# Decoder of two post-norm layers on eight cores: first scores of layer B in one row, `open_out` of tile 0 moved up, both rotary transpositions ahead of a product, a third expert in split F32R

## The chip, the cores and the metric

The kernel runs on all 8 cores of one Trainium2 chip. Each core does the whole network for 4 of the 32 sequences and talks to no other core. The metric is the device time of the slowest core, in microseconds (us). A profile is one execution on the slowest core; its times count from the start of that core's span. TensorE is PE in the rows (PEld are its weight loads), VectorE is DVE, ScalarE is ACT, GpSimd is POOL, SyncE is SP.

## The reference, cut to what matters

```python
x = _layernorm(x + linear_attention(x))                    # layer A
x = _layernorm(x + causal_attention(q=x, kv=ctx, Wo, bo))  # layer B
x = _layernorm(x + moe(x))                                 # layer C
x = _layernorm(x + rotary_causal_attention(x, Wo, bo))     # layer D
x = _layernorm(x + attention(q=x, kv=ctx, rel_bias, mask)) # layer E
x = _layernorm(x + last_expert(x) * router_prob(x))        # layer F

def moe(x):   # 2 shared experts, 4 routed, top 2, hidden width 512
    weights = softmax(x @ gate_w + gate_b)
    shared = (relu(x @ sw1 + sb1) @ sw2 + sb2).sum(axis=experts) / 2
    eo = relu(x @ rw1 + rb1) @ rw2 + rb2
    return shared + (top2(eo, weights)).sum(axis=experts)

def rope(Y):  # queries and keys of layer D
    return Y * cos + turned(Y) * sin
```

All attention layers have 16 heads of width 8; sequences are 64 long, the model width is 128, everything is float32.

## The kernel before, in words

A core's 4 sequences are 256 tokens, held as two tiles (t = 0, 1) of 128 tokens, two sequences each. Each engine has its instruction list written out by hand; an engine runs its list strictly in order, and semaphores hold it back. No scheduler decides anything, so the order of the code is the order of the work.

**An attention layer.** `project` makes the queries of a tile on TensorE into `ps_m`, `take_q` copies them on ScalarE. `scores` multiplies them with keys that were spread over heads by a 0/1 mask (`mask_keys_B`, `mask_keys`, `mask_turned_keys`), 8 heads at once, into the banks `ps_s`, where a causal mask or a bias already stands (`mask`, `seed`). VectorE takes the row maxima of both halves of the heads (`maximum`) and subtracts them (`shift`), ScalarE exponentiates (`exponentiate`), TensorE transposes the result (`turn_probs`, `turn_last_probs` for the last half of tile 1), ScalarE or VectorE copies it to SBUF (`take_probsT`), TensorE multiplies with the values (`attend`). VectorE divides by the sums (`divide_heads`), TensorE transposes (`turn_heads`), ScalarE copies (`take_headsT`). Then `open_out` starts the output sum `y_sum[t]` with the residual, turned back by a product with the identity (`xT_bias`, which GpSimd makes in `add_output_bias`, holds residual plus output bias), and `project_out` adds the heads' product. VectorE and ScalarE (or GpSimd) do the norm on that sum, and `turn_x` transposes the normed tile for the next layer. Tile 0 goes first; in TensorE's list its `open_out` stands right ahead of its `project_out`. Both `y_sum[t]` and the products of `attend` lie in the bank `ps_m[t]`.

**Feed-forward C.** Six experts in blocks of 128 hidden units. `hidden_half` and `hidden` make a block, `activate` is the ReLU on ScalarE, `output` multiplies a block, three blocks behind, into an accumulator. Experts 0 and 1 (the shared ones) run for each tile apart, experts 2, 3 and 4 for both tiles at once (256 columns), expert 5 again for each tile apart. For the experts in `SPLIT` the weights and the input are parted by VectorE into a rounded F32R value and its rest (`split_weight`, `split_input`), and a float32 product is put together from three F32R products. VectorE then adds the experts' sums, weighted by the gate, into `y_C`.

**Layer D** has rotary keys: `open_rotated` puts the bias rows, `project_rotated` the products of queries and keys, plain and turned; VectorE multiplies with cos and sin (`rope_products`) and adds (`rope_sum`). The first `KEYS_ACT` of 8 head masks of the keys are done by ScalarE (`mask_keys`), the rest by GpSimd (`mask_turned_keys`).

`keep_busy` issues bfloat16 products of zeros that nobody reads; they stand where TensorE would otherwise be idle.

Of the kernel before, what the change touches and what calls it, by code (L numbers as in the profile page):

```python
# [9 lines left out]
ALU = mybir.AluOpType  # L10
# [9 lines left out]
P = 128  # L20
# [25 lines left out]
EXPERT_COLS = 2 * F  # L46
KEYS_ACT, MASK_SPLIT = 4, 3
KEYS_B_ACT, KEYS_B_DVE = range(0, 6), range(6, 8)
# [57 lines left out]
def build(nc, x, xT_in, ctxT_in, pack_a, pack_b, pack_c, rows, w_experts, b2_rows, rel_table, key_mask, out):  # L106
    with ExitStack() as ctx:
# [70 lines left out]
        base_e = sb("base_e", [P, T, NR])  # L178
        w_hi, w_lo = (sb(n, [P, 2, F], F32R) for n in ("w_hi", "w_lo"))
        x_hi, x_lo = (sb(n, [P, N], F32R) for n in ("x_hi", "x_lo"))  # L180
# [92 lines left out]
        SHARED_SUM = NE + 2  # L273
        SPLIT = (NS + 1, NS + 2)
        SUMS = SHARED_SUM + NE
# [46 lines left out]
        def _(pe):  # L322
# [164 lines left out]
            def attend(lay, t, half):  # L487
                if (t, half) == (1, 1):
                    pe.wait_ge(s_probsT_early, lay.a + 1)
                else:  # L490
                    pe.wait_ge(s_probsT[half], lay.tile(t))
                if lay is not LAYER_D:
                    pe.wait_ge(s_vB if lay is LAYER_B else s_vE, 1)
                for i in range(half * PAIRS, (half + 1) * PAIRS):
                    if (t, half, i) == (1, 1, PAIRS + 2):
                        pe.wait_ge(s_probsT[1], lay.tile(1))
                    for b in range(BT):
                        mm = pe.matmul(ps_m[t][batch(b), i * 2 * HV:(i + 1) * 2 * HV], probsT[:, t, i, batch(b)],  # L498
                                       v_heads[lay.name][:, t * BT + b, i, :], start=True, stop=True)
                if half:  # L500
                    mm.then_inc(s_av, 1)
# [5 lines left out]
            def project_out(lay, t):  # L507
                pe.wait_ge(s_headsT, lay.tile(t))
                pe.matmul(y_sum[t], headsT[:, t, :], W(f"{lay.name}_wo"), start=False, stop=True).then_inc(s_y, 1)  # L509

            def open_out(lay, t):

                if lay is not LAYER_E:
                    pe.wait_ge(s_xT_bias, lay.tile(t))
                source = xT[:, lay.norm, :] if lay is LAYER_E else xT_bias
                pe.matmul(y_sum[t], source[:, tok(t)], ident, start=True, stop=False)

            def attention_body(lay, following=None):
# [9 lines left out]
                turn_last_probs(lay)  # L528
                open_out(lay, 0)
                project_out(lay, 0)  # L530
                attend(lay, 1, 0)
                attend(lay, 1, 1)
                if following:
                    pe.matmul(ps_s[1][1][:], nothing[:].broadcast_to([P, P]), nothing[:].broadcast_to([P, 512]),
                              start=True, stop=True).then_inc(s_marked, 1)
                    centre_gate()
                elif lay is LAYER_B:
                    turn_x(1, 0)
                else:
                    open_last(0)  # L540
# [9 lines left out]
                if following:  # L550
                    project(following, 0)
                    keep_busy(ps_t[0], 1)
                    scores(following, 0, 0)
                    scores(following, 0, 1)
                    turn_x(n, 1)
                    keep_busy(ps_t[0], 1)
                    project(following, 1)
                    keep_busy(ps_t[0], 1)
                    for half in range(HALVES):
                        scores(following, 1, half)  # L560
                else:
# [105 lines left out]
            def feed_forward_C():  # L667
# [19 lines left out]
                for j in range(TOGETHER, C_BLOCKS):  # L687
                    hidden_half(0, j, 1)
                    if j == C_BLOCKS - 2:
                        output(0, TOGETHER, 1)  # L690
                for j in range(TOGETHER + 1, C_BLOCKS):
                    output(0, j, 1)

# [34 lines left out]
            project(LAYER_B, 0)  # L728
            turn_x(0, 1)

            scores(LAYER_B, 0, 0)
            scores(LAYER_B, 0, 1)
            project(LAYER_B, 1)

            pe.wait_ge(s_vB, 1)
# [8 lines left out]

            turn_x(2, 0)
            open_rotated(0, 1)
            project_rotated(0, 0)
            project_rotated(0, 1)
            masks(LAYER_D, 0)
            open_rotated(1, 0)  # L750
            open_rotated(1, 1)
            turn_x(2, 1)
            project_rotated(1, 0)
# [15 lines left out]
        def _(act):  # L769
# [32 lines left out]

            def take_context_E():
                act.wait_ge(s_context_mm, 2)
                act.wait_ge(s_zeros, 2)
                take_values("E", ps_s[1][1], 0, BC, s_vE)
                act.copy(kT["E"][:], ps_s[1][1][:, N:2 * N]).then_inc(s_kT, 1)

# [36 lines left out]
            def mask_keys(t, some):  # L845

                act.wait_ge(s_rope_k, t + 1)
                for i in some:
                    last = act.activation(k_heads["D"][:, t * BT:(t + 1) * BT, i, :],  # L849
                                          qkT[:, t, 1, :].rearrange("p (b s) -> p b s", b=BT), ACT.Copy,  # L850
                                          scale=A("half_mask")[:, i:i + 1])
                if i == KEYS_ACT - 1:
                    last.then_inc(s_kh_act, 1)
# [91 lines left out]
            def feed_forward_C():  # L945
                for j in range(APART):
                    activate(0, j, t=1)
                take_gate()
                for j in range(APART, TOGETHER):
                    activate(0, j)  # L950
                for t in range(T):
                    for j in range(TOGETHER, C_BLOCKS):
                        if t and j == TOGETHER + 2:
                            deviation(2, 0)
# [14 lines left out]
            mask_keys_B(KEYS_B_ACT[5:])  # L969
            take_q(LAYER_B, 0)  # L970
            take_xT(0, 1)
            take_context_E()
            take_q(LAYER_B, 1)
# [4 lines left out]
            take_xT(2, 1)  # L978
            mask_keys(0, range(MASK_SPLIT, KEYS_ACT))
            mask_keys(1, range(0, KEYS_ACT))  # L980
            for t in range(T):
# [370 lines left out]
        def _(pool):  # L1352
# [39 lines left out]
            def mask_turned_keys(t):  # L1392

                shape = [P, BT, HH - KEYS_ACT, S]
                pool.wait_ge(s_rope_k, t + 1)
                pool.tensor_tensor(k_heads["D"][:, t * BT:(t + 1) * BT, KEYS_ACT:, :],
                                   qkT[:, t, 1, :].rearrange("p (b s) -> p b s", b=BT).unsqueeze(2).broadcast_to(shape),
                                   A("half_mask")[:, KEYS_ACT:].unsqueeze(1).unsqueeze(3).broadcast_to(shape), ALU.mult)\
                    .then_inc(s_kh_pool, 1)
# [146 lines left out]
```

## Time and profile before

| what | value |
|---|---|
| median of 3 runs | 87.63 us (87.05 to 87.64) |
| the profiled execution | 87.95 us, of which the span on the slowest core is 86.2 us |
| spans of the 8 cores | 84.4 to 86.2 us |
| busy time in the span | PE 75.6 us (88%), DVE 59.2 (69%), ACT 51.6 (60%), POOL 22.9 (27%) |
| mean granted clock of TensorE | 0.987 to 0.996 |

Busy shares are averages over very different stages: feed-forward C (about 26 to 49 us) has TensorE at work without a break, the attention layers (about 14 to 26, 49 to 65 and 65 to 77 us) hand a tile from engine to engine. So what counts is which wait ends last in each stage, and that is read from the chain of waits and the timelines below.

### The profile page before, as it was taken

The page shows a single profiled execution, that of the slowest core. Times are in us where ns is not written, and L with a number is a line of the kernel's source. Part 1 is how long each engine was busy: PE and PEld are TensorE (multiplying, and loading weights), DVE is VectorE, ACT ScalarE, POOL GpSimd, SP SyncE. Part 2 cuts the span into 40 slices and gives each one's busy share as a digit, 9 for nine tenths or more (in the row PEclk, how much of TensorE's full clock was granted, in tenths as well). Part 3 has the DMA queues.
Part 4 walks back from the last instruction along what each step waited for, and adds up shares of the span by engine and source line. Part 5 has one row for each costly group of instructions (what it writes and reads, how often), then busy time and mean ns, then how long its engine had stood idle before and what let it go on. Part 6 is the DMA issues. An engine that isn't in the chain of part 4 may idle for free.

```text
span 86.2 us, 1927 instructions; the slowest of 8 cores (84.4 to 86.2 us)
## 1 busy us (share of the span) xinstructions
PE 75.6 (88%) x702; PEld 58.4 (68%) x702; DVE 59.2 (69%) x168; ACT 51.6 (60%) x137; POOL 22.9 (27%) x32
## 2 busy tenths in 40 slices
PE   5899995969969999999999898889999899989910
PEld 2397653328749999999999796338773348879900
DVE  2213888698842899989506396998874998755770
ACT  4133666759438648756564524699856298837670
POOL 7310106400002029900000043699000000208820
PEclk9999999999999999999999999999999999999998
DMA  0889999999998100000000000000000000000002
GB/s 16 161 205 224 243 271 321 303 316 318 259 141 222 42 4 0 0 0 0 8 0 0 0 0 0 0 0 8 0 0 0 0 0 8 0 0 0 0 4 65
DMA packets 3197, 6.75 MB, mean 78 GB/s; under 512 B 370, under 2 KB 1779, under 8 KB 3188
## 3 DMA queue, kind: packets, MB, share of 16 engines
q1 hardware_dynamic: 2900, 6.44, 28.8%
q10 hardware_dynamic: 288, 0.20, 0.7%
q8 instruction: 5, 0.08, 0.4%
q14 instruction: 4, 0.03, 0.1%
HBM read 6.50 MB, written 0.13 MB: 77 GB/s over the span
## 4 chain that ended last, share of the span: by engine, by line
PE 55%; DVE 21%; ACT 11%; issue 4%; POOL 3%; DMA 3%; ACTq 0%
PE ps_s L643 7%; PE ps_m L498 5%; PE ps_s L609 5%; PE ps_m L643 4%; PE ps_s L457 4%; DMA row<-in_rows 3%; DVE row_max L1118 3%; ACT k_heads_D L849 3%; DVE stats L1058 2%; PE ps_t L471 2%; ACT probs L858 2%; PE ps_m L509 2%; PE ps_s L627 2%; PE ps_t L643 2%; POOL g_exp L1371 2%
## 5 line engine op out<-in xcount | busy, mean ns | idle before, releaser
L898 ACT ACTIVATE shifted<-ps_s,pc 128x128 f32<-128x128 f32 (+1 forms) x44 | 16.5, 395 | 8.9 <-PE ps_s L609 4.9
L1355 POOL TENSOR_TENSOR rstd<-var_eps,minus_half 128x1 f32<-128x1 f32 x6 | 3.4, 565 | 46.6 <-DVE var_eps L1066 46.6
L609 PE MATMUL ps_s<-xT,w_ff 128*128 128x128 f32 x64 | 11.3, 279 | 0.0
L609 PEld LDWEIGHTS ps_s<-xT,w_ff 128*128 128x128 f32 x64 | 9.1, 192 | 0.2 <-ACT shifted L898 0.2
L643 PE MATMUL ps_s<-w_ff,shifted 128*128 128x128 f32 x48 | 8.7, 282 | 0.0
L1118 DVE TENSOR_REDUCE row_max<-ps_s 128x16 f32<-128x1024 f32 x6 | 7.3, 1224 | 1.1 <-PE ps_s L457 0.9
L1132 DVE TENSOR_TENSOR shifted<-ps_s,row_max 128x512 f32<-128x512 f32 x12 | 7.7, 686 | 0.2
L643 PEld LDWEIGHTS ps_s<-w_ff,shifted 128*128 128x128 f32 x48 | 7.1, 191 | 0.2
L471 PEld LDWEIGHTS ps_t<-pa,probs 128*128 128x128 f32 x36 | 3.8, 140 | 4.5 <-ACT probs L858 4.3
L471 PE MATMUL ps_t<-pa,probs 128*128 128x128 f32 x36 | 5.7, 286 | 1.3 <-ACT probs L858 1.1
L858 ACT ACTIVATE probs<-shifted 128x512 f32<-128x512 f32 x9 | 5.5, 629 | 2.0 <-DVE shifted L1132 1.9
L1406 POOL TENSOR_TENSOR rel_keys<-rel,key_neg 128x1024 f32<-128x1024 f32 x2 | 4.7, 2382 | 3.6 <-issue 3.6
L643 PE MATMUL ps_t<-w_ff,shifted 128*128 128x128 f32 x32 | 5.2, 289 | 0.3 <-ACT shifted L898 0.3
L457 PE MATMUL ps_s<-k_heads_B,qT 64*64 64x512 f32 x32 | 4.7, 612 | 0.3
L849 ACT ACTIVATE k_heads_D<-qkT,pa 128x128 f32<-128x128 f32 x8 | 2.7, 393 | 3.7 <-DVE qkT L1113 3.7
L643 PE MATMUL ps_m<-w_ff,shifted 128*128 128x128 f32 x32 | 4.9, 274 | 0.0
L643 PEld LDWEIGHTS ps_t<-w_ff,shifted 128*128 128x128 f32 x32 | 4.3, 190 | 0.7 <-ACT shifted L898 0.6
L643 PEld LDWEIGHTS ps_m<-w_ff,shifted 128*128 128x128 f32 x32 | 4.3, 190 | 0.1
L326 PE MATMUL ps_s<-nothing 128*128 128x512 bf16 x7 | 3.1, 594 | 0.9 <-POOL nothing L1410 0.9
L1073 DVE TENSOR_SCALAR x_new<-ps_m,mean_var,rstd 128x128 f32<-128x128 f32 x6 | 2.4, 408 | 2.1 <-ACT rstd L824 1.3
L1058 DVE BATCH_NORM_STATS2 stats<-ps_m 128x6 f32<-128x128 f32 x6 | 1.8, 299 | 3.0 <-PE ps_m L509 2.8
L877 ACT COPY probsT<-ps_t 128x512 f32<-128x512 f32 x6 | 3.4, 585 | 0.5 <-PE ps_t L471 0.2
(210 smaller groups left out, 178.9 us busy)
## 6 DMA issues: line engine op xcount, KB each, us to landing
w_ff<-in_w_experts SPq DMA_DIRECT2D x7, 512.0 KB, 11.4
pc<-in_pack_c SPq DMA_DIRECT2D x1, 606.0 KB, 9.2
rel<-in_rel_table SPq DMA_DIRECT2D x2, 256.0 KB, 17.0
b<-in_b_rows SPq DMA_DIRECT2D x1, 448.0 KB, 17.2
pb<-in_pack_b SPq DMA_DIRECT2D x1, 289.5 KB, 4.7
pa<-in_pack_a SPq DMA_DIRECT2D x1, 140.0 KB, 3.6
pb<-in_pack_b SPq DMA_DIRECT2D x1, 128.5 KB, 3.8
xT<-in_xT SPq DMA_DIRECT2D x1, 128.0 KB, 2.8
```

What stands on the lines that cost most here:

```text
L457: mm = pe.matmul(ps_s[t][half][batch(b), :], q[rows_, batch(b)], k_heads[lay.name][rows_, t * BT + b, :, :], start=False, stop=True, skip_ ...
L471: mm = pe.transpose(ps_t[half][:, i * P:(i + 1) * P], probs[:, t, first:first + 2, :], ident)
L498: mm = pe.matmul(ps_m[t][batch(b), i * 2 * HV:(i + 1) * 2 * HV], probsT[:, t, i, batch(b)], v_heads[lay.name][:, t * BT + b, i, :], start= ...
L609: pe.matmul(h_bank[(mine - 1) % 3][:, tok(t)], w1(expert(f, j), j % FB), xT[:, 1 + 3 * f, tok(t)], start=True, stop=True).then_inc(s_mm1, 1)
L643: pe.matmul(acc_bank[group][t][:, t * D:(t + 1) * D], h[:, (f * C_BLOCKS + j) % RING, tok(t)], w2(e, j % FB), start=first and f == 0 and ( ...
L849: last = act.activation(k_heads["D"][:, t * BT:(t + 1) * BT, i, :], qkT[:, t, 1, :].rearrange("p (b s) -> p b s", b=BT), ACT.Copy, scale=A ...
L858: act.activation(probs[:, t, some, :], shifted[:, t, some, :], ACT.Exp, scale=HD**-0.5 if lay is not LAYER_E else 1.0).then_inc(s_exp, 1)
L898: act.activation(h[:, k % RING, some], bank_[:, some], ACT.Relu if f == 0 else ACT.Gelu, bias=W("C_b1" if f == 0 else "F_b1")[:, j:j + 1]) ...
L1058: dve.bn_stats(stats[:, t, :], y).then_inc(s_stats, 1)
L1118: dve.tensor_reduce(row_max[:, t, :], ps_s_tile[t][:].rearrange("p (h k) -> p h k", k=S), AX.X, ALU.max)\
L1132: dve.tensor_tensor(shifted[:, t, some, :], ps_s[t][half][:].rearrange("p (h k) -> p h k", k=S), row_max[:, t, some].unsqueeze(2).broadcas ...
L1406: pool.tensor_tensor(rel_keys[:, t, :, :], rel[:], key_neg[:, t, :].unsqueeze(1).broadcast_to([P, H, S]), ALU.add)\
```

## The change

- **Layer B, entry.** The transposition of tile 1 (`turn_x(0, 1)`) stood ahead of the scores of tile 0 in TensorE's list; now the scores of tile 0 come first, with one `keep_busy` ahead of them. On ScalarE the copies of layer E's values and keys (`take_context_E`, now two functions) move ahead of the copy of tile 1's transposition.
- **`open_out` of tile 0** moves up in layers B, D and E: in B behind `project(B, 1)`, in D to the head of the attention body, in E into the place of a `keep_busy` behind the transposition of tile 1. To leave it untouched in the bank, `attend` of tile 0 no longer opens its products with `start=True`.
- One more `keep_busy` in B's body, ahead of `turn_x(1, 0)`.
- **Feed-forward C.** `SPLIT` gets expert 2, so 4 more blocks are three F32R products; on ScalarE the gate's exponential goes behind the first of these blocks.
- **Into layer D.** `turn_x(2, 0)` moves ahead of the last `output` of tile 1, and ScalarE's `deviation(2, 0)` one activation later; `turn_x(2, 1)` moves ahead of the second `open_rotated` of tile 1. ScalarE does 2 instead of 3 key masks of tile 0 ahead of tile 1's copy, and 3 instead of 4 masks of tile 1; GpSimd does 5 instead of 4 of tile 1, and does `add_output_bias` ahead of them instead of behind.

The core of the diff:

```diff
-KEYS_ACT, MASK_SPLIT = 4, 3
+KEYS_ACT, MASK_SPLIT = (4, 3), 2
...
-        SPLIT = (NS + 1, NS + 2)
+        SPLIT = (NS, NS + 1, NS + 2)
...
                         mm = pe.matmul(ps_m[t][batch(b), i * 2 * HV:(i + 1) * 2 * HV], probsT[:, t, i, batch(b)],
-                                       v_heads[lay.name][:, t * BT + b, i, :], start=True, stop=True)
+                                       v_heads[lay.name][:, t * BT + b, i, :], start=t == 1, stop=True,
+                                       skip_group_check=True)
...
                 n = lay.norm + 1
+                if lay is LAYER_D:
+                    open_out(lay, 0)
                 turn_probs(lay, 0, 0)
...
                 turn_last_probs(lay)
-                open_out(lay, 0)
                 project_out(lay, 0)
...
                 elif lay is LAYER_B:
+                    keep_busy(ps_t[0], 1)
                     turn_x(1, 0)
...
                     turn_x(n, 1)
-                    keep_busy(ps_t[0], 1)
+                    open_out(following, 0)
                     project(following, 1)
...
-                for j in range(TOGETHER + 1, C_BLOCKS):
-                    output(0, j, 1)
+                output(0, TOGETHER + 1, 1)
+                output(0, TOGETHER + 2, 1)
+                turn_x(2, 0)
+                output(0, TOGETHER + 3, 1)
...
             project(LAYER_B, 0)
-            turn_x(0, 1)
-
+            keep_busy(ps_t[0], 1)
             scores(LAYER_B, 0, 0)
             scores(LAYER_B, 0, 1)
+            turn_x(0, 1)
             project(LAYER_B, 1)
+            open_out(LAYER_B, 0)
...
-            turn_x(2, 0)
             open_rotated(0, 1)
...
             open_rotated(1, 0)
+            turn_x(2, 1)
             open_rotated(1, 1)
-            turn_x(2, 1)
...
             for j in range(APART):
                     activate(0, j, t=1)
-                take_gate()
                 for j in range(APART, TOGETHER):
                     activate(0, j)
+                    if j == APART:
+                        take_gate()
...
-                        if t and j == TOGETHER + 2:
+                        if t and j == TOGETHER + 3:
                             deviation(2, 0)
...
+            take_values_E()
+            take_keys_E()
             take_xT(0, 1)
-            take_context_E()
             take_q(LAYER_B, 1)
...
-            for t in range(T):
-                mask_turned_keys(t)
+            mask_turned_keys(0)
             add_output_bias(LAYER_D)
+            mask_turned_keys(1)
```

TensorE's list at the entry of layer B, both kernels in one piece. `ps_m<-pa,x_new` is a `turn_x`, `ps_m<-xT,pb` a `project`, `ps_t<-nothing` a `keep_busy`, `ps_s<-k_heads_B,qT` the scores of a tile, `ps_m<-pa,xT_bias` an `open_out`:

```order
 L391 MATMUL ps_m<-pa,x_new 128x128
 L406 MATMUL ps_m<-xT,pb 128x128
+L326 MATMUL ps_t<-nothing 128x512
+L457 MATMUL ps_s<-k_heads_B,qT 64x512 x4
 L391 MATMUL ps_m<-pa,x_new 128x128
-L457 MATMUL ps_s<-k_heads_B,qT 64x512 x4
 L406 MATMUL ps_m<-xT,pb 128x128
+L518 MATMUL ps_m<-pa,xT_bias 128x128
 L396 MATMUL ps_s<-causal,id 128x512 x2
```

Tile 1's transposition has gone behind tile 0's scores, and tile 0's `open_out` stands among the masks of tile 1.

TensorE's list from the end of feed-forward C into layer D, before. `ps_t<-w_ff,shifted` are outputs of expert 5, `ps_t<-pa,x_new` is `turn_x(2, t)`, the `row` products are `open_rotated`, the `xT,pc` ones `project_rotated`:

```order
L643 MATMUL ps_t<-w_ff,shifted 128x128 x3
L391 MATMUL ps_t<-pa,x_new 128x128
L439 MATMUL ps_s<-row 128x128 x2
L416 MATMUL ps_m<-xT,pc 128x128 x2
L416 MATMUL ps_s<-xT,pc 128x128 x2
L396 MATMUL ps_s<-causal,id 128x512 x2
L439 MATMUL ps_m<-row 128x128 x2
L439 MATMUL ps_s<-row 128x128 x2
L391 MATMUL ps_t<-pa,x_new 128x128
```

The same stretch now:

```order
L647 MATMUL ps_t<-w_ff,shifted 128x128 x2
L391 MATMUL ps_t<-pa,x_new 128x128
L647 MATMUL ps_t<-w_ff,shifted 128x128
L439 MATMUL ps_s<-row 128x128 x2
L416 MATMUL ps_m<-xT,pc 128x128 x2
L416 MATMUL ps_s<-xT,pc 128x128 x2
L396 MATMUL ps_s<-causal,id 128x512 x2
L439 MATMUL ps_m<-row 128x128 x2
L391 MATMUL ps_t<-pa,x_new 128x128
L439 MATMUL ps_s<-row 128x128 x2
```

Each transposition stands one step earlier, so the last output and the last bias product now stand behind it.

GpSimd's list in layer D, before (`k_heads_D` are key masks of tiles 0 and 1, `xT_bias` the two halves of `add_output_bias`, `k_heads_B<-kT_E` layer E's key masks):

```order
L1355 TENSOR_TENSOR rstd<-var_eps,minus_half 128x1
L1396 TENSOR_TENSOR k_heads_D<-qkT,pa 128x2x256 x2
L1381 TENSOR_SCALAR xT_bias<-xT,pc 128x128 x2
L1387 TENSOR_TENSOR k_heads_B<-kT_E,pa 128x2048
L1355 TENSOR_TENSOR rstd<-var_eps,minus_half 128x1 x2
```

And now:

```order
L1366 TENSOR_TENSOR rstd<-var_eps,minus_half 128x1
L1407 TENSOR_TENSOR k_heads_D<-qkT,pa 128x2x256
L1392 TENSOR_SCALAR xT_bias<-xT,pc 128x128 x2
L1407 TENSOR_TENSOR k_heads_D<-qkT,pa 128x2x320
L1398 TENSOR_TENSOR k_heads_B<-kT_E,pa 128x2048
```

The biases stand between the two key masks, and the second mask has grown from 512 to 640 elements a partition.

## Rows read from the trace of the kernel before

**Rows 1.** the page: granted clock of TensorE, 40 slices, tenths

```profile
PEclk9999999999999999999999999999999999999998
```

**Rows 2.** timeline, entry of layer B: start, length (us) [idle before]

```profile
14.10 0.37 ACT L841 ACTIVATE qT<-ps_m,pb 128x128 f32<-128x128 f32 x1 [0.17 <-PE ps_m L406]
...
14.90 1.09 PE L457 MATMUL ps_s<-k_heads_B,qT 64*64 64x512 f32 x8
...
15.18 0.79 ACT L786 COPY v_heads_E<-ps_s 64x256 f32<-64x256 f32 x2
...
15.93 0.49 PE L406 MATMUL ps_m<-xT,pb 128*128 128x128 f32 x2
...
15.98 0.37 ACT L807 COPY kT_E<-ps_s 128x256 f32<-128x256 f32 x1
...
16.87 1.19 PE L457 MATMUL ps_s<-k_heads_B,qT 64*64 64x512 f32 x8
...
18.55 1.22 DVE L1118 TENSOR_REDUCE row_max<-ps_s 128x16 f32<-128x1024 f32 x1
```

**Rows 3.** timeline, layer B, around `project_out` of tile 0

```profile
22.38 0.37 ACT L887 ACTIVATE headsT<-ps_m,pb 128x128 f32<-128x128 f32 x1 [0.53 <-PE ps_m L505]
...
22.80 0.30 PEld L509 LDWEIGHTS ps_m<-pb,headsT 128*128 128x128 f32 x2
...
22.82 0.42 DVE L1150 COPY probsT<-ps_s 128x256 f32<-128x256 f32 x1 [0.17 <-PE ps_s L483]
```

**Rows 4.** chain of waits, feed-forward C: start, duration (us), step

```profile
33.99 0.43 PE ps_s L627 x2
...
37.63 0.12 PE ps_s L623
```

**Rows 5.** groups, VectorE, 28 to 43 us: busy, mean ns | idle

```profile
L1237 DVE TENSOR_TENSOR w_lo<-w_ff,w_hi 128x512 fp32r<-128x512 f32 x2 | 1.4, 692 | 0.1
...
L1235 DVE CAST w_hi<-w_ff 128x512 fp32r<-128x512 f32 x2 | 0.8, 419 | 0.0
```

**Rows 6.** timeline, feed-forward C, VectorE and GpSimd

```profile
31.33 0.29 DVE L1244 TENSOR_TENSOR x_lo<-xT,x_hi 128x128 fp32r<-128x128 f32 x1
...
31.76 4.73 POOL L1406 TENSOR_TENSOR rel_keys<-rel,key_neg 128x1024 f32<-128x1024 f32 x2 [3.63 <-issue]
...
31.98 2.30 DVE L1249 TENSOR_TENSOR b_sum<-b 128x128 f32<-128x128 f32 x1
...
45.28 0.61 DVE L1259 SCALAR_TENSOR_TENSOR y_C<-ps_s,g_weights,y_C 128x128 f32<-128x128 f32 x2 [2.20 <-PE ps_s L643]
```

**Rows 7.** timeline, from feed-forward C into layer D

```profile
48.28 0.75 PE L643 MATMUL ps_t<-w_ff,shifted 128*128 128x128 f32 x4 [0.25 <-ACT shifted L898]
...
51.09 0.34 DVE L1073 TENSOR_SCALAR x_new<-y_C,mean_var,rstd 128x128 f32<-128x128 f32 x1
...
51.21 0.99 ACT L849 ACTIVATE k_heads_D<-qkT,pa 128x128 f32<-128x128 f32 x3 [1.77 <-DVE qkT L1113]
...
52.12 0.27 ACT L828 COPY xT<-ps_t 128x128 f32<-128x128 f32 x1
```

**Rows 8.** timeline, layer D

```profile
51.80 0.69 DVE L1113 TENSOR_TENSOR qkT<-rotating 128x128 f32<-128x128 f32 x1
...
54.62 1.28 ACT L849 ACTIVATE k_heads_D<-qkT,pa 128x128 f32<-128x128 f32 x4 [1.94 <-DVE qkT L1113]
...
54.66 1.05 POOL L1396 TENSOR_TENSOR k_heads_D<-qkT,pa 128x512 f32<-128x512 f32 x1 [2.32 <-DVE qkT L1113]
...
55.69 1.19 POOL L1381 TENSOR_SCALAR xT_bias<-xT,pc 128x128 f32<-128x128 f32 x2
...
55.99 1.20 PE L457 MATMUL ps_s<-k_heads_D,qkT 64*64 64x512 f32 x8 [0.23 <-ACT k_heads_D L849]
...
61.59 0.30 PEld L509 LDWEIGHTS ps_m<-pc,headsT 128*128 128x128 f32 x2
```

**Rows 9.** chain of waits, layer E, tile 0

```profile
73.59 0.22 PE ps_m L516 x2
```

More of the change, by code:

```diff
@@ L178, in build @@
         base_e = sb("base_e", [P, T, NR])
-        w_hi, w_lo = (sb(n, [P, 2, F], F32R) for n in ("w_hi", "w_lo"))
+        w_hi, w_lo = (sb(n, [P, 3, F], F32R) for n in ("w_hi", "w_lo"))
         x_hi, x_lo = (sb(n, [P, N], F32R) for n in ("x_hi", "x_lo"))
@@ L508, in project_out @@
                 pe.wait_ge(s_headsT, lay.tile(t))
-                pe.matmul(y_sum[t], headsT[:, t, :], W(f"{lay.name}_wo"), start=False, stop=True).then_inc(s_y, 1)
+                pe.matmul(y_sum[t], headsT[:, t, :], W(f"{lay.name}_wo"), start=False, stop=True,
+                          skip_group_check=True).then_inc(s_y, 1)
             def open_out(lay, t):
@@ L515, in open_out @@
                 source = xT[:, lay.norm, :] if lay is LAYER_E else xT_bias
-                pe.matmul(y_sum[t], source[:, tok(t)], ident, start=True, stop=False)
+                pe.matmul(y_sum[t], source[:, tok(t)], ident, start=True, stop=False, skip_group_check=True)
             def attention_body(lay, following=None):
                 n = lay.norm + 1
+                if lay is LAYER_D:
+                    open_out(lay, 0)
                 turn_probs(lay, 0, 0)
@@ L801, in mask_keys_B, with take_values_E @@
                     last.then_inc(s_kh["B"], 1)
-            def take_context_E():
+            def take_values_E():
                 act.wait_ge(s_context_mm, 2)
@@ L806, in take_context_E, with take_keys_E @@
                 take_values("E", ps_s[1][1], 0, BC, s_vE)
+            def take_keys_E():
+                act.wait_ge(s_context_mm, 2)
                 act.copy(kT["E"][:], ps_s[1][1][:, N:2 * N]).then_inc(s_kT, 1)
@@ L851, in mask_keys @@
                                           scale=A("half_mask")[:, i:i + 1])
-                if i == KEYS_ACT - 1:
+                if i == KEYS_ACT[t] - 1:
                     last.then_inc(s_kh_act, 1)
@@ L978, in _ @@
             take_xT(2, 1)
-            mask_keys(0, range(MASK_SPLIT, KEYS_ACT))
-            mask_keys(1, range(0, KEYS_ACT))
+            mask_keys(0, range(MASK_SPLIT, KEYS_ACT[0]))
+            mask_keys(1, range(0, KEYS_ACT[1]))
             for t in range(T):
@@ L1392, in mask_turned_keys @@
             def mask_turned_keys(t):
-                shape = [P, BT, HH - KEYS_ACT, S]
+                shape = [P, BT, HH - KEYS_ACT[t], S]
                 pool.wait_ge(s_rope_k, t + 1)
-                pool.tensor_tensor(k_heads["D"][:, t * BT:(t + 1) * BT, KEYS_ACT:, :],
+                pool.tensor_tensor(k_heads["D"][:, t * BT:(t + 1) * BT, KEYS_ACT[t]:, :],
                                    qkT[:, t, 1, :].rearrange("p (b s) -> p b s", b=BT).unsqueeze(2).broadcast_to(shape),
-                                   A("half_mask")[:, KEYS_ACT:].unsqueeze(1).unsqueeze(3).broadcast_to(shape), ALU.mult)\
+                                   A("half_mask")[:, KEYS_ACT[t]:].unsqueeze(1).unsqueeze(3).broadcast_to(shape), ALU.mult)\
                     .then_inc(s_kh_pool, 1)
```

## The prediction

> **What bounds the kernel now.** First the page: TensorE's granted clock stands at full level, the upper of its two (2.4 GHz), in every slice but the last [rows 1], so no stage is to be explained by the clock. Then the chain of waits, which I cut into stages. In feed-forward C it is TensorE alone: products stand end to end, so there a shorter product is a gain at its full length. In the attention layers it hands a tile from engine to engine; there I read the timeline around each edit and ask for each edit what ends last in front of the next joint step. What the edits touch are four such places: the entry of layer B [rows 2], the `project_out` of tile 0 in B [rows 3], D [rows 8] and E [rows 9], the middle of feed-forward C [rows 4 to 6], and the entry of layer D [rows 7].
>
> **Layer B, entry.** Tile 0's queries are in SBUF at 14.10 + 0.37 = 14.47, but its scores start at 14.90 [rows 2], as the transposition of tile 1, which waits for the norm of tile 1, stands ahead in TensorE's list. With the scores first they wait for the queries alone; from a ScalarE copy to the scores behind it lie 0.09 us (55.90 to 55.99 [rows 8]), so they start at 14.52 to 14.56, and all of tile 0's chain (maxima, exponentials, transposition, values) comes 0.34 to 0.38 earlier. The new `keep_busy` lies in the wait for that copy and costs nothing.
>
> Tile 1 pays. Its transposition now follows the scores, which end at about 14.54 + 1.09 = 15.63. ScalarE meanwhile does the moved copies of layer E: 14.47 + 0.79 + 0.37 = 15.63, so they are hidden by the scores. Then a transposition of about 0.30 (the length of one weight load pair [rows 3]), a copy of 0.27 [rows 7] and two hand-offs bring `project(B, 1)` to about 16.28 instead of 15.93. Its way from there to the scores is unchanged at 16.87 - 15.93 = 0.94: scores at 17.22, their end at 18.41, the maxima at about 18.5. Before, the maxima of tile 1 began at 18.55, as VectorE was still busy with tile 0. So tile 1 is no later than it was: what it loses on TensorE it had been losing in VectorE's queue. `open_out` fits between `project` and the masks while ScalarE copies the queries.
>
> **`project_out` of tile 0 in B.** Before, its weights load at 22.80, just behind the 0.37 copy of headsT that ends at 22.75 [rows 3]. headsT is tile 0's, so it comes at 22.39 and `project_out` at 22.43; `open_out` is no longer in the way. VectorE must still copy tile 1's last probabilities (22.82, 0.42) before it takes the sum; these wait for tile 1's exponentials and, on TensorE, for `turn_heads(0)`, which moves with tile 0, so they move by some 0.3 too. I take **0.36** for layer B; the bounds are 0, if tile 1's maxima slip by as much as tile 0 gains, and 0.38.
>
> **Feed-forward C.** A float32 block of expert 2 costs TensorE 0.43; one F32R product takes 0.12, three take 0.36 [rows 4]. Four blocks: 4 x 0.07 = **0.28**, in full, since TensorE stands end to end there. The price is on VectorE: one more cast (0.42) and one more subtraction (0.69) [rows 5], 1.11, ahead of the parting of the input. That now ends at 31.62 [rows 6] and would end at 32.73; the expert's first product stands at 33.99 in the chain [rows 4], so 1.26 of cover is left, and both ends move alike with layer B. Without that cover the lateness would be paid one to one. All that VectorE does behind it (the gate, the bias sums, then the experts' sums) comes about 1.1 later too; it still had 2.20 idle ahead of expert 4's sum at 45.28 [rows 6], which is cover enough. The gate's exponential goes behind an activation; nobody waits for it that early.
>
> At one place the Trainium skill speaks against this. b_sum, a sum of 128 x 128 from SBUF, took 2.30 while GpSimd ran its two rel_keys additions (31.76, 4.73) [rows 6]; a subtraction four times as large took 0.69 [rows 5]. The Trainium skill (SBUF — State Buffer, section "SBUF: two separate sides") says that a VectorE instruction with two SBUF inputs and a GpSimd instruction that reads SBUF lock each other out for a whole instruction, and the trace agrees. The third subtraction has two SBUF inputs, but rel_keys waits for the parted input, so the two cannot meet.
>
> **Entry of layer D.** Moving `turn_x(2, 0)` ahead of the last output brings tile 0's transposition some 0.2 forward, but the last output of tile 1 (48.28 to 49.03 [rows 7]) then waits for it and ends up to 0.1 later; VectorE does the statistics of tile 1 ahead of tile 0's rotary product, so I count 0 here, between -0.1 and +0.1. The gain is in tile 1's transposition: x_new is there at 51.09 + 0.34 = 51.43, and its copy starts at 52.12. TensorE can now transpose at 51.47 and is done by about 51.8. ScalarE does two masks instead of three: 51.21 + 2/3 x 0.99 = 51.87. So the copy starts at 51.84 to 51.87 and everything of tile 1 (rotary products, keys, and tile 0's scores, which stand behind them in TensorE's list) comes about **0.27** earlier.
>
> **Inside layer D.** Scores of tile 1 start at 55.99, when ScalarE's four masks (54.62, 1.28) are done; GpSimd's four ended at 54.66 + 1.05 = 55.71 [rows 8]. Now ScalarE has three, 0.96, and GpSimd five, 1.05 x 640/512 = 1.31. With all of it 0.27 earlier GpSimd ends at 54.39 + 1.31 = 55.70: tile 1's scores gain 0.29 - 0.08 = 0.21. Tile 0 gains more: ScalarE's value copies and its first exponential stand behind the masks, so 0.27 + 0.32 = 0.59 at most. `project_out` of tile 0 (61.59) stands behind ScalarE's exponentials of tile 1, a seed copy and headsT, and in TensorE's list it no longer has `open_out` in front. Between 0.21 and 0.59 I take 0.36 in all, nearer to tile 1's, as ScalarE must do tile 1's exponentials first: **0.09** beyond the 0.27. `add_output_bias` ahead of the second mask is 1.19 long [rows 8] and fits into the time in which GpSimd waited for the keys of tile 1 (2.32 idle ahead of 54.66); behind it layer E's key masks start earlier, not later.
>
> **Layer E.** `open_out` is 0.22 in front of `project_out` in the chain [rows 9]. Between 0 and 0.22: in B headsT ended only 0.05 ahead of the load that stood behind `open_out` [rows 3], and most of the 0.22 would turn into a wait for headsT here too; I take **0.05**. Its new place was held by a filler, so there it costs nothing.
>
> **The sum.** 0.36 + 0.28 + 0.27 + 0.09 + 0.05 = 1.05. The profiled execution took 87.95 (span 86.2, 1.75 around it), so 86.90 of its own; it lies 0.32 over the median of 87.63, against which I get 86.6.
>
> **Rivals.** *Tile 1 takes over.* In B the maxima of tile 1 slip by what tile 0 gains, in D the GpSimd masks set the end. For it: in both places tile 1's new start lies within 0.1 us of the old limit by my own sum. Against it: the end of each layer's first norm hangs on tile 0. It leaves 0.1 + 0.28 + 0.21 = 0.59: 87.0.
>
> *A port in the way.* VectorE's rope_sum of tile 0's queries took 0.69 at 51.80, against 0.29 of an equal sum [rows 6]; GpSimd's first key mask, which ended at 54.66 - 2.32 = 52.34, ran beside it [rows 8]. Now GpSimd's biases follow that mask at once. If the first bias (1.19/2 = 0.6) gets in ahead of the waiting rope_sum, this ends at about 53.1 instead of 52.49. The next rotary step in VectorE's list could start at about 52.9 (tile 1's copy ends at 52.13, and two products behind it take about 0.75 like the two outputs of [rows 7]), so some 0.2 of layer D's gain goes: 86.8. Against it: b_sum ended at 34.28 in the middle of rel_keys' 4.73 [rows 6], so a waiting VectorE got its turn between two GpSimd instructions. The rule of the Trainium skill above says that whoever starts first holds the ports; by it the bias, once started, would hold them for its whole 0.6.
>
> *The clock falls (slower).* A filler goes between layers D and E, and ahead of `turn_x(2, 0)` TensorE now stands idle for about 0.6. If the granted clock fell to its lower level (1.2 GHz) there, products would take twice as long: the 0.75 of the last outputs and the 1.20 of the scores [rows 7, 8] alone would add 1.95, to 88.5; it decides from 1.05 us of TensorE's critical time at the lower level on. Against it: the clock stayed up through all the waits of the attention layers [rows 1], and the filler's place is taken by a product as long. The Trainium skill (TensorE: Matmul & The Clock Gate, section "What's actually happening") says that the chip sets this clock by how busy TensorE has lately been, which is the direction of this rival.
>
> **How the numbers follow.** Forecast 0.55, tile 1 takes over 0.25, the port 0.14, the clock 0.06. The bounds of the unknown terms (B 0 to 0.38, D 0.21 to 0.59, E 0 to 0.22) make 86.1 to 87.2 of the first three; with 0.1 for the spread of the runs, 86.0 to 87.3. A change of 1% (0.88 us, about what a measurement of this kernel can tell from none) lies below the forecast's 1.05 by little: most of the forecast's chance, half of the port's and little of tile 1's make faster 0.56, within 1% 0.39, slower 0.05.
>
> **What the new profile would show.** Scores of tile 0 in B at about 14.55 and maxima of tile 1 still near 18.5 from the same start; feed-forward blocks of expert 2 with 0.36 of F32R and no wait of TensorE for VectorE at the first; tile 1's copy into layer D right behind two masks; scores of tile 1 in D released by GpSimd; clock at full level. I would be wrong if tile 1's maxima in B slip, if a rope_sum waits longer, or if TensorE stands waiting for the parted input.

## The result and the profile after

| | median, us | lowest to highest | runs |
|---|---|---|---|
| before | 87.78 | 87.05 to 89.06 | 19 |
| after | 86.39 | 85.94 to 87.69 | 19 |

The ratio is 0.9853, 95% interval 0.9832 to 0.9875: about 1.29 us faster, where 1.05 was forecast (86.6, range 86.0 to 87.3). Of several kernels here single executions took some per cent longer than the rest, some of them with a lower granted clock on some cores: medians and ranges hold them, ratios leave them out. In the profiled execution of the changed kernel the slowest core began its work 0.9 us later than the one profiled before, so the two cannot be laid over each other from the start of the span. I count both from one instruction ahead of every edit: the x_new with which tile 0 enters layer B. VectorE's x_new rows of tile 0 mark the way through the kernel. Before (start, length in us):

```profile
12.49 0.35 DVE L1073 TENSOR_SCALAR x_new<-y_A,mean_var,rstd 128x128 f32<-128x128 f32 x1
...
24.50 0.41 DVE L1073 TENSOR_SCALAR x_new<-ps_m,mean_var,rstd 128x128 f32<-128x128 f32 x1 [0.66 <-ACT rstd L824]
...
48.01 0.35 DVE L1073 TENSOR_SCALAR x_new<-y_C,mean_var,rstd 128x128 f32<-128x128 f32 x1 [0.66 <-ACT rstd L824]
...
63.67 0.40 DVE L1073 TENSOR_SCALAR x_new<-ps_m,mean_var,rstd 128x128 f32<-128x128 f32 x1
...
83.80 0.35 DVE L1073 TENSOR_SCALAR x_new<-y_F,mean_var,rstd 128x128 f32<-128x128 f32 x1 [0.43 <-ACT rstd L824]
```

After, the same rows; the last in both is the kernel's last norm, which belongs to tile 1:

```profile
13.40 0.35 DVE L1084 TENSOR_SCALAR x_new<-y_A,mean_var,rstd 128x128 f32<-128x128 f32 x1
...
25.07 0.41 DVE L1084 TENSOR_SCALAR x_new<-ps_m,mean_var,rstd 128x128 f32<-128x128 f32 x1 [0.66 <-ACT rstd L833]
...
48.28 0.34 DVE L1084 TENSOR_SCALAR x_new<-y_C,mean_var,rstd 128x128 f32<-128x128 f32 x1 [0.66 <-ACT rstd L833]
...
63.28 0.40 DVE L1084 TENSOR_SCALAR x_new<-ps_m,mean_var,rstd 128x128 f32<-128x128 f32 x1
...
83.39 0.35 DVE L1084 TENSOR_SCALAR x_new<-y_F,mean_var,rstd 128x128 f32<-128x128 f32 x1 [0.43 <-ACT rstd L833]
```

Behind layer B that is 24.50 - 12.49 = 12.01 before and 25.07 - 13.40 = 11.67 after; behind C 35.52 and 34.88; behind D 51.18 and 49.88; at the end 71.31 and 69.99. So B gave 0.34, C 0.30, D 0.66, and E and F 0.02. The medians of the 8 cores (in the table of the experiments) say the same within 0.02, and TensorE's granted clock was full in every slice but the last:

```profile
PEclk9999999999999999999999999999999999999996
```

**Entry of layer B and `project_out`** (timeline; answers to [rows 2, 3]):

```profile
15.01 0.37 ACT L850 ACTIVATE qT<-ps_m,pb 128x128 f32<-128x128 f32 x1 [0.17 <-PE ps_m L406]
...
15.43 1.19 PE L457 MATMUL ps_s<-k_heads_B,qT 64*64 64x512 f32 x8 [0.24 <-ACT qT L850]
...
19.49 1.23 DVE L1129 TENSOR_REDUCE row_max<-ps_s 128x16 f32<-128x1024 f32 x1 [0.29 <-PE ps_s L457]
...
22.95 0.37 ACT L896 ACTIVATE headsT<-ps_m,pb 128x128 f32<-128x128 f32 x1 [0.17 <-PE ps_m L506]
...
23.37 0.30 PEld L510 LDWEIGHTS ps_m<-pb,headsT 128*128 128x128 f32 x2 [0.26 <-ACT headsT L896]
```

Tile 0's scores now start 0.05 behind their queries. Tile 1's maxima start at 19.49 - 13.40 = 6.09, before at 18.55 - 12.49 = 6.06: tile 1 did not slip, although VectorE now waits 0.29 for its scores. The `project_out` weights wait 0.26 for headsT, so `open_out` is out of the way and headsT is next.

**Feed-forward C.** The chain of waits at expert 2 (the three F32R products of one block) and, from the timeline, the parted input (answers to [rows 4, 6]):

```profile
35.14 0.12 PE ps_s L627
35.26 0.12 PE ps_s L628
35.38 0.13 PE ps_s L629
```

```profile
32.97 0.29 DVE L1255 TENSOR_TENSOR x_lo<-xT,x_hi 128x128 fp32r<-128x128 f32 x1
...
33.45 2.46 DVE L1260 TENSOR_TENSOR b_sum<-b 128x128 f32<-128x128 f32 x1
...
45.55 0.61 DVE L1270 SCALAR_TENSOR_TENSOR y_C<-ps_s,g_weights,y_C 128x128 f32<-128x128 f32 x2 [1.79 <-PE ps_s L647]
```

This block takes 0.37 and the three others 0.36 each, where each took 0.43; with the outputs between them the four blocks take 2.10 in the chain (34.56 to 36.66), where they took 2.40 (33.99 to 36.39). The parted input ends at 33.26, and at 45.55 VectorE still has 1.79 of idle time of the 2.20: covered as said.

**From C into D, and inside D** (timeline; answers to [rows 7, 8]):

```profile
48.15 0.35 ACT L907 ACTIVATE shifted<-ps_s,pc 128x128 f32<-128x128 f32 x1
...
48.68 0.33 PE L391 MATMUL ps_t<-pa,x_new 128*128 128x128 f32 x1 [0.16 <-DVE x_new L1084]
...
49.27 0.35 DVE L1270 SCALAR_TENSOR_TENSOR y_C<-ps_t,g_weights,y_C 128x128 f32<-128x128 f32 x1 [0.65 <-PE ps_t L647]
...
50.20 0.15 DVE L1077 TENSOR_SCALAR var_eps<-mean_var 128x1 f32<-128x1 f32 x1
50.27 0.60 DVE L1110 SCALAR_TENSOR_TENSOR rotating<-ps_m,pc 128x128 f32<-128x128 f32 x2
...
51.82 0.69 DVE L1124 TENSOR_TENSOR qkT<-rotating 128x128 f32<-128x128 f32 x1
51.88 0.27 ACT L837 COPY xT<-ps_t 128x128 f32<-128x128 f32 x1
...
52.34 1.22 POOL L1392 TENSOR_SCALAR xT_bias<-xT,pc 128x128 f32<-128x128 f32 x2
...
54.42 1.26 POOL L1407 TENSOR_TENSOR k_heads_D<-qkT,pa 128x640 f32<-128x640 f32 x1 [0.86 <-DVE qkT L1124]
...
55.83 1.20 PE L457 MATMUL ps_s<-k_heads_D,qkT 64*64 64x512 f32 x8 [0.30 <-POOL k_heads_D L1407]
```

The ReLU at 48.15 is the one that the last output of tile 1 reads; it ends 0.22 behind the start of x_new at 48.28. The rotary product of tile 0 (`rotating`) now starts 0.07 behind the start of var_eps, which stands ahead of it in VectorE's list. Before, it was 0.25:

```profile
49.99 0.15 DVE L1066 TENSOR_SCALAR var_eps<-mean_var 128x1 f32<-128x1 f32 x1
50.24 0.61 DVE L1099 SCALAR_TENSOR_TENSOR rotating<-ps_m,pc 128x128 f32<-128x128 f32 x2
```

Tile 1's copy (51.88) comes 0.77 behind its x_new at 51.11, where it was 1.03 [rows 7], GpSimd releases the scores of tile 1, and rope_sum takes the 0.69 that it took before [rows 8].

### The profile page after: what moved, and what is told of

Read it like the earlier page. It is cut to its first block, busy times and chain, and to the rows that moved or that the text cites. A ratio compares the mean times of both kernels' runs of the same rounds, so it can differ in the third digit from the quotient of the medians.

```text
span 85.8 us, 1942 instructions; the slowest of 8 cores (83.4 to 85.8 us)
## 1 busy us (share of the span) xinstructions
PE 76.7 (89%) x707; PEld 58.9 (69%) x707; DVE 59.9 (70%) x170; ACT 51.5 (60%) x136; POOL 23.2 (27%) x32
## 4 chain that ended last, share of the span: by engine, by line
PE 56%; DVE 20%; ACT 10%; issue 4%; POOL 3%; DMA 3%; ACTq 0%
PE ps_s L457 7%; PE ps_s L647 7%; PE ps_s L613 6%; DVE row_max L1129 4%; PE ps_m L647 4%; DMA row<-in_rows 3%; PE ps_m L510 3%; PE ps_m L498 2%; DVE shifted L1143 2%; ACT probs L867 2%; PE ps_m L406 2%; POOL g_exp L1382 2%; DVE stats L1069 2%; PE ps_s L628 2%; PE ps_s L627 2%
## 5 line engine op out<-in xcount | busy, mean ns | idle before, releaser
L627 PE MATMUL ps_s<-x_hi,w_hi 128*128 128x256 f32 x12 | 4.4, 363 | 0.0
```

The lines of the kernel that those rows point to most:

```text
L627: pe.matmul(to, w_hi[:, n, block_], x_hi[:], start=True, stop=False)
```

## The experiments

All but e4 and e9 take the changed kernel and undo one part, so a part is worth what its undoing loses; e4 and e9 try an order that neither kernel has. The table holds x_new starts, counted from the x_new that enters layer B, as medians over the 8 cores (us); "maxima" are those of tile 1 in B.

| kernel | maxima | behind B | behind C | tile 1 behind C | behind D | end |
|---|---|---|---|---|---|---|
| before | 6.06 | 12.01 | 35.52 | 38.61 | 51.19 | 71.32 |
| after | 6.09 | 11.68 | 34.89 | 37.72 | 49.90 | 70.01 |
| e1, first turn undone | 6.09 | 11.68 | 34.89 | 37.97 | 50.15 | 70.26 |
| e2, third F32R undone | 6.09 | 11.68 | 35.19 | 38.03 | 50.20 | 70.30 |
| e3, entry of B undone | 6.06 | 12.02 | 35.23 | 38.06 | 50.24 | 70.35 |
| e4, turn between halves | 6.89 | 12.84 | 36.04 | 38.88 | 51.06 | 71.18 |
| e5, second turn undone | 6.09 | 11.68 | 34.89 | 37.72 | 50.11 | 70.23 |
| e6, key split undone | 6.09 | 11.68 | 34.89 | 37.72 | 50.04 | 70.15 |
| e7, no new fillers | 6.09 | 11.68 | 34.89 | 37.72 | 49.89 | 70.00 |
| e8, `open_out` moves undone | 6.00 | 11.67 | 34.87 | 37.71 | 49.88 | 70.03 |
| e9, masks of tile 1 early | 6.01 | 11.67 | 34.88 | 37.72 | 49.89 | 70.00 |

The row of e4 is that of its five cores whose clock stayed up. The times against before are given with each; a ratio's interval is some 0.4% wide to either side, so it is the table that tells the small parts apart.

**e1: `turn_x(2, 0)` back behind the last output.**

```diff
-                turn_x(2, 0)
                 output(0, TOGETHER + 3, 1)
+                turn_x(2, 0)
...
-                        if t and j == TOGETHER + 3:
+                        if t and j == TOGETHER + 2:
                             deviation(2, 0)
```

> The changed kernel, but turn_x(2, 0) stands behind the last output of tile 1 again and ScalarE's deviation(2, 0) one activation earlier. Theory 1 (the part that the prediction counted at 0 is the missing 0.25 us): tile 0's rotary product waits for TensorE again, x_new of tile 1 comes 0.2 to 0.3 us later counted from the norm of layer A, ratio to the kernel before about 0.988. Theory 2 (the prediction's step: VectorE's statistics of tile 1 hold it anyway): no loss, ratio 0.985, and x_new of tile 1 within 0.1 us of where the changed kernel has it.

Measured: 86.83 (86.54 to 87.17), ratio 0.988 (0.9847 to 0.9913). From layer D on, the kernel is 0.25 later than after. Its timeline at the same place:

```profile
46.94 0.61 ACT L907 ACTIVATE shifted<-ps_s,pc 128x128 f32<-128x128 f32 x2
...
47.07 0.34 DVE L1084 TENSOR_SCALAR x_new<-y_C,mean_var,rstd 128x128 f32<-128x128 f32 x1 [0.66 <-ACT rstd L833]
...
48.13 0.35 DVE L1270 SCALAR_TENSOR_TENSOR y_C<-ps_t,g_weights,y_C 128x128 f32<-128x128 f32 x1 [0.71 <-PE ps_t L647]
...
48.55 0.71 PE L416 MATMUL ps_m<-xT,pc 128*128 128x128 f32 x4
...
49.30 0.61 DVE L1110 SCALAR_TENSOR_TENSOR rotating<-ps_m,pc 128x128 f32<-128x128 f32 x2
```

From x_new to tile 0's rotary product 49.30 - 47.07 = 2.23 pass here, 50.27 - 48.28 = 1.99 after: 0.24. The product starts 0.04 behind the end of the projection that it reads (48.55 + 0.71), so TensorE held it. And y_C of tile 1, which reads the last output, starts 1.06 behind x_new here and 0.99 after. That it comes sooner after is not the transposition's doing: e1 also puts ScalarE's `deviation(2, 0)` back, and with that the last ReLU ends 0.48 behind the start of x_new (46.94 + 0.61 - 47.07), in the changed kernel 0.22. There the last output has its ReLU at 48.50 and still waits for x_new and the transposition at 48.68. The two moves belong together in e1; what each gives alone was not run.

**e2: expert 2 back in plain float32.**

```diff
-        SPLIT = (NS, NS + 1, NS + 2)
+        SPLIT = (NS + 1, NS + 2)
```

> The changed kernel with only two experts in F32R. Theory 1: feed-forward C is 0.28 to 0.30 us longer, nothing else moves, ratio to the kernel before about 0.9885; VectorE parts the input 1.1 us earlier. Theory 2 (VectorE's longer list costs something later that eats the gain): ratio 0.985 or below.

Measured: 86.58 (86.45 to 87.01), ratio 0.9861 (0.9829 to 0.9894); by the table 0.30 later behind C, and 0.29 at the end. The chain has the block as one pair again, with no wait ahead of it:

```profile
34.02 0.43 PE ps_s L631 x2
34.45 0.22 PE ps_s L647 x2
```

The saving arrives in full; the extra VectorE work costs nothing.

**e3: the entry of layer B as before.**

```diff
-            keep_busy(ps_t[0], 1)
+            turn_x(0, 1)
             scores(LAYER_B, 0, 0)
             scores(LAYER_B, 0, 1)
-            turn_x(0, 1)
...
+            take_xT(0, 1)
             take_values_E()
             take_keys_E()
-            take_xT(0, 1)
```

> The changed kernel, but at the entry of layer B the old order on TensorE (tile 1's transposition ahead of tile 0's scores, no filler there) and on ScalarE. open_out of tile 0 stays early. Theory 1 (tile 0's start carries layer B's gain): scores of tile 0 0.38 us later, project_out of tile 0 0.2 to 0.35 us later, ratio about 0.989. Theory 2 (tile 1 has taken over, the gain in B is that of the moved open_out): project_out of tile 0 within 0.1 us, ratio 0.985 to 0.986.

Measured: 86.82 (86.43 to 88.21), ratio 0.9867 (0.9831 to 0.9902); 0.34 later behind B and at the end. TensorE on one core:

```profile
13.72 0.33 PE L391 MATMUL ps_m<-pa,x_new 128*128 128x128 f32 x1 [0.58 <-DVE x_new L1084]
13.98 1.09 PE L457 MATMUL ps_s<-k_heads_B,qT 64*64 64x512 f32 x8
```

Tile 0's scores stand behind tile 1's transposition again. All of B's gain is the order at its entry; `open_out`, still moved up in e3, adds nothing to it.

**e4: tile 1's transposition between the two halves of tile 0's scores**, to see what the place within the row is worth.

```diff
             scores(LAYER_B, 0, 0)
-            scores(LAYER_B, 0, 1)
             turn_x(0, 1)
+            scores(LAYER_B, 0, 1)
```

> The changed kernel with turn_x(0, 1) between the two halves of tile 0's scores, a version that no one of the two kernels has. In the changed kernel's trace VectorE stands idle 0.29 us ahead of tile 1's maxima in layer B, waiting for its scores. Theory 1 (tile 1 is now the last in B): scores of tile 1 start some 0.4 us earlier, maxima of tile 1 0.1 to 0.3 us earlier, tile 0's maxima 0.1 us later, layer B 0.1 to 0.2 us shorter, ratio 0.983 to 0.984. Theory 2 (tile 0 still sets the end of layer B): the later scores of tile 0 cost 0.1 us, ratio 0.986 to 0.987.

Measured: 88.88 (88.8 to 89.41), ratio 1.0128 (1.0088 to 1.0169), slower than before; neither theory had that. On core 0, where the clock stayed up:

```profile
12.71 1.08 PE L457 MATMUL ps_s<-k_heads_B,qT 64*64 64x512 f32 x4 [0.24 <-ACT qT L850]
13.72 0.33 PE L391 MATMUL ps_m<-pa,x_new 128*128 128x128 f32 x1
13.98 1.07 PE L457 MATMUL ps_s<-k_heads_B,qT 64*64 64x512 f32 x4
```

Four products take 1.08 by themselves, while all eight took 1.19 in one row (15.43 above). Parted, both halves are paid in full, and layer B ends 12.84 - 11.68 = 1.16 later. On cores 2, 5 and 6 the clock fell besides; the windows of core 2 (busy us and count by engine, then the granted clock) and the page:

```profile
14.00:16.00 2.00, 2.00 (x8) 0.51 (x7) 0.06 (x1) 0.37 (x2) 0.60 (x1) 0.71 0.98 286
16.00:20.00 4.00, 4.00 (x15) 1.49 (x16) 2.54 (x4) 1.59 (x3) 0.00 (x0) 0.50 0.98 326
```

```profile
PEclk9999999555999999999999999999999999999999
```

0.50 is the lower level, 1.2 GHz. On cores 2 and 5 it fell between 14 and 16 us; what TensorE did ahead of the fall are the four scores, the transposition and the four scores. On core 6 it fell only at about 21 us, further on in layer B. Behind B these cores stand at 15.15, 15.20 and 13.66 where the others stand at 12.84: another 0.8 to 2.4. So the clock, the prediction's third rival, can fall in layer B, though I had looked for it at layers D and E; in the profile of the changed kernel it fell on no core before the last slices.

**e5: `turn_x(2, 1)` and ScalarE's third mask of tile 0 as before.**

```diff
-KEYS_ACT, MASK_SPLIT = (4, 3), 2
+KEYS_ACT, MASK_SPLIT = (4, 3), 3
...
-            turn_x(2, 1)
             open_rotated(1, 1)
+            turn_x(2, 1)
```

> The changed kernel, but turn_x(2, 1) stands behind the second open_rotated of tile 1 again and ScalarE does three key masks ahead of tile 1's copy. Times are counted from the start of x_new of tile 0 in layer A. Theory 1 (the second transposition carries its own 0.25 us into layer D, beside the 0.25 of the first): x_new of tile 1 ahead of layer D stays at 37.72, tile 0's maxima in D go from 41.08 to 41.33, the last x_new from 70.01 to 70.26, ratio about 0.988. Theory 2 (the first transposition alone carries it): under 0.1 us lost, ratio 0.985.

Measured: 86.48 (86.33 to 86.81), ratio 0.9874 (0.9836 to 0.9913); 0.21 later behind D, 0.22 at the end.

```profile
49.67 0.99 ACT L858 ACTIVATE k_heads_D<-qkT,pa 128x128 f32<-128x128 f32 x3 [1.92 <-DVE qkT L1124]
...
50.56 0.24 ACT L837 COPY xT<-ps_t 128x128 f32<-128x128 f32 x1
```

Behind three masks the copy starts 1.01 after its x_new (49.55), in the changed kernel 0.77: 0.24 of the 0.27 forecast. The copy itself is 0.24 long here and 0.27 in the changed kernel, so it ends only 0.21 sooner there, and 0.21 is what layer D gains.

**e6: the key masks of tile 1 shared four and four, biases behind them.**

```diff
-KEYS_ACT, MASK_SPLIT = (4, 3), 2
+KEYS_ACT, MASK_SPLIT = (4, 4), 2
...
-            mask_turned_keys(0)
+            for t in range(T):
+                mask_turned_keys(t)
             add_output_bias(LAYER_D)
-            mask_turned_keys(1)
```

> The changed kernel, but four key masks on ScalarE and four on GpSimd for both tiles, and GpSimd's output biases behind both. Theory 1 (ScalarE's fourth mask held up the value copies and tile 0's first exponential): x_new of tile 0 behind layer D goes from 49.90 to about 50.05, ratio about 0.9865. Theory 2 (tile 1's scores set it, and GpSimd's longer mask gave that back): under 0.05 us lost, or a gain, ratio 0.985 or below.

Measured: 86.61 (85.91 to 88.12), ratio 0.9876 (0.9842 to 0.9909); 0.14 later behind D. TensorE's scores of tile 1, and on ScalarE the exponentials of tile 0 and its headsT:

```profile
56.10 1.20 PE L457 MATMUL ps_s<-k_heads_D,qkT 64*64 64x512 f32 x8 [0.23 <-ACT k_heads_D L858]
```

```profile
57.04 1.15 ACT L867 ACTIVATE probs<-shifted 128x512 f32<-128x512 f32 x2
...
61.28 0.37 ACT L896 ACTIVATE headsT<-ps_m,pc 128x128 f32<-128x128 f32 x1
```

ScalarE in the changed kernel:

```profile
56.51 1.17 ACT L867 ACTIVATE probs<-shifted 128x512 f32<-128x512 f32 x2
...
60.80 0.35 ACT L896 ACTIVATE headsT<-ps_m,pc 128x128 f32<-128x128 f32 x1
```

Counted from the x_new that enters B (13.74 in this profile, 13.40 after), tile 1's scores are earlier with four and four (42.36 against 42.43), yet tile 0's first exponential is 0.19 later (43.30 against 43.11) and its headsT 0.14 (47.54 against 47.40). What the uneven split buys is ScalarE's time for tile 0. e6 also puts the biases behind the masks, and `open_out` at the head of the body reads them; but the transposition behind `open_out` waits 0.20 for the exponentials, so the biases are not what is late:

```profile
57.72 0.94 PEld L471 LDWEIGHTS ps_t<-pa,probs 128*128 128x128 f32 x8 [0.20 <-ACT probs L867]
```

**e7: both new `keep_busy` taken out.**

```diff
-                    keep_busy(ps_t[0], 1)
                     turn_x(1, 0)
...
-            keep_busy(ps_t[0], 1)
             scores(LAYER_B, 0, 0)
```

> The changed kernel without the two keep_busy that it adds in layer B. Theory 1 (they fill waits and hold nothing): no time moves by more than 0.05 us on a core whose clock stays up, ratio 0.985. Theory 2 (the clock rival: layer B is near the point at which the granted clock falls): on some of the 8 cores the clock falls to 0.5 somewhere between 14 and 28 us, those cores lose 0.5 to 2.5 us, ratio 0.99 to 1.01.

Measured: 86.56 (86.08 to 88.81), ratio 0.9859 (0.9816 to 0.9902). In the profile no core lost its clock, and no stage moved but for 0.27 on core 2 in B (the changed kernel, with its fillers, has 0.27 on core 2 in C). One of the four executions took 88.81; in it cores 6 and 7 had a mean granted clock of 0.961 and spans of 86.9 and 86.7. It has no trace, and e9, which has the fillers, had an execution of 94.23 with 0.81 to 0.89 on cores 0 to 3, so whether the fillers ever hold the clock up stays open.

**e8: the three `open_out` of tile 0 back ahead of their `project_out`.**

```diff
-                                       v_heads[lay.name][:, t * BT + b, i, :], start=t == 1, stop=True,
-                                       skip_group_check=True)
+                                       v_heads[lay.name][:, t * BT + b, i, :], start=True, stop=True)
...
-                if lay is LAYER_D:
-                    open_out(lay, 0)
...
                 turn_last_probs(lay)
+                open_out(lay, 0)
                 project_out(lay, 0)
...
-                    open_out(following, 0)
+                    keep_busy(ps_t[0], 1)
...
-            open_out(LAYER_B, 0)
```

> The changed kernel with open_out of tile 0 right ahead of project_out again in all three layers, and the filler between D and E back. Theory 1 (the moved open_out is nearly worthless: ahead of project_out TensorE stands idle for 0.26 to 0.28 us in B and D for headsT, and open_out is 0.22 long): at most 0.1 us lost in all, last x_new at 70.01 to 70.1, ratio 0.985 to 0.986. Theory 2 (it was in the way, as the old chain had it): 0.2 us per layer, last x_new at 70.4 to 70.6, ratio 0.99 to 0.992.

Measured: 86.42 (86.22 to 86.83), ratio 0.9867 (0.9831 to 0.9903); 0.02 at the end, nothing in B and D. In B:

```profile
21.93 0.37 ACT L893 ACTIVATE headsT<-ps_m,pb 128x128 f32<-128x128 f32 x1 [0.24 <-PE ps_m L505]
...
22.06 0.30 PEld L517 LDWEIGHTS ps_m<-pa,xT_bias 128*128 128x128 f32 x2
...
22.35 0.30 PEld L509 LDWEIGHTS ps_m<-pb,headsT 128*128 128x128 f32 x2
```

`open_out` runs while ScalarE copies headsT, and the weights load 0.05 behind that copy, 9.96 behind the x_new at 12.39; after it is 23.37 - 13.40 = 9.97. Tile 1's maxima in B come 0.09 sooner in e8, so up in its new place `open_out` does cost tile 1 a little, and nothing waits for that.

**e9: tile 1's projection in B behind tile 1's two masks**, an attempt to go further: the masks then fill the wait for the copy of xT.

```diff
-            project(LAYER_B, 1)
-            open_out(LAYER_B, 0)
...
+            project(LAYER_B, 1)
+            open_out(LAYER_B, 0)
```

> The changed kernel, with the two causal masks of tile 1 in layer B ahead of project(B, 1), in the wait for tile 1's copy, instead of behind project and open_out. In the changed kernel tile 1's scores start 0.18 us after the copy of their queries, against 0.05 for tile 0, since the masks are still in TensorE's list, and VectorE stands idle 0.29 us ahead of tile 1's maxima. Times counted from the start of x_new of tile 0 in layer A. Theory 1 (tile 1 is the last in B now): tile 1's maxima from 6.09 to 5.95, x_new of tile 0 behind layer B from 11.68 to 11.55, the last x_new from 70.01 to 69.88, ratio 0.9835 to 0.984. Theory 2 (tile 0's headsT sets layer B's end): maxima earlier, but 11.68 stays, ratio 0.985.

Measured: 86.44 (86.02 to 94.23), ratio 0.9864 (0.9806 to 0.9922). Tile 1's maxima come 0.08 earlier, B's end stays (11.67). Tile 1 has room in B; tile 0's headsT sets the end. No experiment beats the changed kernel clear of noise.

## Why the prediction was right, and the step that was not

The direction, and the place of each gain but one, came out; the time fell into the range. The undone parts add up to 0.34 + 0.29 + 0.25 + 0.22 + 0.14 + 0.02 = 1.26, against 71.32 - 70.01 = 1.31 for all together, so they hardly depend on each other.

- **Layer B**, forecast 0.36, measured 0.34 (e3). The scores start when the queries are there and tile 1's maxima stay at 6.09. "Tile 1 takes over" did not happen in B; e9 shows that tile 1 even has slack. The forecast had their start at about 18.5, 6.0 on this count: the 0.09 between is `open_out`, which did not fit in for nothing (e8).
- **Feed-forward C**, forecast 0.28, measured 0.29 to 0.30 (e2). The 1.11 more of VectorE stayed in its cover: the first F32R product starts at 34.32 in the timeline, 1.06 behind the parted input at 33.26. b_sum took 2.46 beside GpSimd's rel_keys, as 2.30 before [rows 6], and nobody waited for it.
- **Moving `turn_x(2, 0)`**, forecast 0 between -0.1 and +0.1, measured 0.25 (e1). This is the step that failed. I had said that the last output would end up to 0.1 later, and that VectorE's statistics of tile 1 held tile 0's rotary product in any case. In the kernel before, the statistics were not its last input: of the 0.25 from var_eps to the rotary product 0.18 was a wait for the projection on TensorE, as in e1, where the projection ends 0.04 ahead of that product. With the transposition moved up the projection is there in time, and now the statistics are the limit. And these came 0.06 sooner, not later: the last output did wait for the transposition, but its ReLU had come 0.26 sooner, as `deviation(2, 0)` went one activation later on ScalarE. The forecast gave that edit no price. 0.18 + 0.06 = 0.24, which is e1. With 0.25 in place of 0 the sum would have been 1.30.
- **Moving `turn_x(2, 1)`**, forecast 0.27, measured 0.21 to 0.22 (e5). The copy starts 0.24 sooner but is 0.03 longer.
- **Inside D**, forecast 0.09, measured 0.14 (e6). That GpSimd's masks release tile 1's scores was right (1.26 against an estimate of 1.31), and it costs tile 1 0.07; the gain came by way of tile 0's exponentials, the path of the upper of my two bounds.
- **`open_out`**, forecast 0.05, measured 0.02 (e8). What turned up in its place is the wait for headsT.
- **The port** did not matter: rope_sum began at the same distance from x_new as before (0.71) and took 0.69 both times. By the rows it ran from 51.82 to 52.51 and GpSimd's first bias from 52.34, so the bias did not get in ahead of it. The Trainium skill (SBUF — State Buffer, section "SBUF: two separate sides") has a started GpSimd instruction hold VectorE off for its whole length; the trace agrees for the key mask, which ended at about 52.34, 0.17 ahead of the end of rope_sum, where an equal sum takes 0.29 [rows 6].
- **The clock** did not fall in the profile of the changed kernel, but e4 shows that the fear was no idle one.

## What to carry to other kernels

An edit that moves a step earlier is costed at its consumer: write down, for each of the consumer's inputs, when it is ready, and take the difference of the last two. I named the statistics as the last input of the rotary product without that subtraction. The two rows of VectorE in the trace before would have given 0.18: 0.25 from start to start, of which 0.07 is what lies between var_eps and its successor where nothing is waited for (13.29 and 13.36 in that trace). Price the small edits as well: moving `deviation(2, 0)` by one activation let the last ReLU end 0.26 sooner, and so the transposition could stand in front of the last output without making anything late. A step put into the middle of products that overlap each other can cost their whole length once more, as in e4.

## What the runs showed of the hardware

- Eight 64 x 512 score products in one row took 1.09 to 1.19, four of them parted from the other four by a transposition 1.07 to 1.08 (e4, core 0, granted clock 1.00): the two halves of the heads overlapped nearly in full where they stood next to each other in TensorE's list, and not at all where they were parted.
- The granted clock can fall on some cores and not on others of one execution: in e4 to 0.50 on three cores, while core 0 held 1.00 in every window of the same stretch. In e3 it fell on core 7 alone, to 0.51 and 0.64 between 22 and 26 us. What sets a core apart from its neighbours there, these traces do not show.
